# Gate, up and down of a quantized feed-forward for two row tiles at once, by seven block products in place of eight

## The diff under test

- Gate and up are computed for two tiles of rows at once, in four chunks of 1024 columns, each by seven block products (4 matmuls each for gate and for up) with sums of quarter blocks: 224 matmuls for two tiles. The blocks of the activations are summed by VectorE (`x_sums`); partial results are copied out of PSUM by ScalarE and added to by VectorE.
- The eight stored blocks (four of the weights, one copied sum or difference each of `t1` to `t4`) of all three weight matrices are written in the second attention stage: GpSimd makes four fp8 operations of 128x512 for each of 48 groups of two pieces. The sums at the start of the feed-forward part are gone.
- Gate and up no longer lie whole in SBUF. The first chunk, the first block of the others and three blocks of down do; the rest streams through a ring of seven units of 512 KB: 18 units for gate and up and 8 for down for every two tiles.
- The residual goes out to HBM and comes back (`spill`, `reload`). GpSimd takes three of the four products gate x up of a chunk, the normalization and rounding of the next tiles and two sums of down.
- Two tiles, not one, are projected in the end of attention. The rounding of the last tiles lies beside the last product but one, into a buffer of its own.

```diff
-    w8_scr = dscr("w8_scr", [2, 128, 32768], FP8)
-    wd_scr = dscr("wd_scr", [7, 128, 4096], BF16)
+    gu_scr = dscr("gu_scr", [4, 8, 128, 2048], BF16)
+    wd_scr = dscr("wd_scr", [8, 128, 4096], BF16)
+    x2_scr = dscr("x2_scr", [NTILE, 128, E], F32)
...
+    combined_at, stored_at = {}, {}
+    for m in range(48):
+        kind, q = group(m)
+        x = 8 + 20 * (2 * m + 1) // 3
+        combined_at[x + 6] = m
+        stored_at[x + 11] = m
+
+    def combine_blocks(engine, own, b11, b12, b21, b22, t1, t2, t3, t4,
+                       done):
+
+        own.count(engine.tensor_tensor(t1, b12, b11, ALU.subtract,
+                                       saturate=False))
+        own.count(engine.tensor_tensor(t3, b22, b12, ALU.subtract,
+                                       saturate=False))
+        own.settle(engine)
+        own.count(engine.tensor_tensor(t2, b22, t1, ALU.subtract,
+                                       saturate=False))
+        own.settle(engine)
+        engine.tensor_tensor(t4, b21, t2, ALU.subtract,
+                             saturate=False).then_inc(done, 1)
...
             @blk.gpsimd
...
+                        need(gpsimd, t_T, combined)
                         need(gpsimd, a_wo, wos)
                         q_evict(gpsimd, 8 * P + m, P, m % 2, m // 2)
...
+                    if s == 1 and x in combined_at:
+                        m = combined_at[x]
+                        gpsimd.wait_ge(t_q, 2 * m + 2)
+                        combine_blocks(
+                            gpsimd, gown,
+                            *(w8[m % 3][:, 512 * b:512 * (b + 1)]
+                              for b in (0, 1, 2, 3, 4, 5, 6, 7)), t_T)
+                        combined += 1
...
-    products7 = (("A11", 0, 0, 0, True), ("A12", 1, 1, 2, True),
-                 ("S2", 0, 2, 5, False), ("S3", 1, None, None, True),
-                 ("S1", 0, 3, 4, False), ("A22", 1, 4, 6, False),
-                 ("S4", 0, 5, 3, False))
+    products7 = (("A11", 0, True, 0), ("A12", 1, True, 2),
+                 ("S2", 0, False, 5), ("S3", 1, True, 6),
+                 ("S1", 0, False, 4), ("A22", 1, False, 7),
+                 ("S4", 0, False, 3))
+    phases = [("GU", 0)]
+    for p in range(1, NP2):
+        phases += [("GU", p), ("D", p - 1)]
+    phases += [("D", LAST)]
+    ring = []
+    for kind, p in phases:
+        if kind == "GU":
+            ring += [("GU", p, n, i) for n in range(1, 4)
+                     for i in range(1, 7)]
+        else:
+            ring += [("D", p, i, h) for i in range(2, 6) for h in range(2)]
...
+            def gate_up(p):
+                for n in range(4):
+                    u = 4 * p + n
+                    for i, (name, y, first, blk_) in enumerate(products7):
...
+                        for w in range(2):
+                            if i == 0:
+                                need(tensor, w_add[w], 3 * u)
+                            elif i == 1:
+                                need(tensor, (f_silu, f_last)[w],
+                                     (4, 1)[w] * u)
+                            elif i == 2:
+                                tensor.wait_ge(w_copy[w], 3 * u + 1)
+                            elif i == 3:
+                                tensor.wait_ge(w_add[w], 3 * u + 1)
+                            elif i == 4:
+                                tensor.wait_ge(w_copy[w], 3 * u + 2)
+                            elif i == 5:
+                                tensor.wait_ge(w_copy[w], 3 * u + 3)
+                            else:
+                                tensor.wait_ge(w_add[w], 3 * u + 2)
+                            for j in range(4):
+                                a = 2048 * w + 512 * j
                                 mm = tensor.matmul(
+                                    out=bank_gu(w, (y + n) % 2),
+                                    lhsT=x_block(name, j),
+                                    rhs=weights[:, a:a + 512],
+                                    start=(first and j == 0), stop=(j == 3),
+                                    skip_group_check=not first)
+                            mm.then_inc(w_ps[w], 1)
+                    if n < 2 and p < LAST:
+                        project(2 * p + 2 + n)
```

More of the change, by code:

```diff
@@ new lines, in build_program, with statistics @@
+    xq = [even[:, 12288 + 2048 * e:14336 + 2048 * e].bitcast(F16)
+          for e in range(2)]
+    xqT = h2[:].bitcast(F16)
+    def statistics(vector, t, halves):
+        e, st, mv_ = t % 2, fst[:, 0:12], fmv[:, 8 * (t % 2):8 * (t % 2) + 2]
+        for f in halves:
+            vown.count(vector.bn_stats(
+                out=fst[:, 6 * f:6 * f + 6],
+                in_=xt[e][:, 512 * f:512 * (f + 1)]))
+        if 1 in halves:
+            vown.settle(vector)
+            vector.bn_aggr(out=mv_, in_=st).then_inc(f_var, 1)
@@ L718, in quantized @@
[L718 to L732, removed]
-            op0=ALU.subtract).then_inc(f_xq, 1)
@@ L736, in build_program, with inverse_root @@
-    ffn_load = {584: 0, 602: 1, 614: 2, 626: 3}
-    ffn_load.update({638 + 4 * i: 4 + i for i in range(5)})
+        scalar.activation(
+            out=fmv[:, 8 * e + 3:8 * e + 4],
+            in_=fmv[:, 8 * e + 1:8 * e + 2], func=AF.Sqrt,
+            bias=epsc[:, 0:1]).then_inc(f_std, 1)
+    def inverse_root(vector, t):
+        e = t % 2
+        vector.wait_ge(f_std, t + 1)
+        vector.reciprocal(fmv[:, 8 * e + 2:8 * e + 3],
+                          fmv[:, 8 * e + 3:8 * e + 4]).then_inc(f_rs, 1)
@@ new lines, in quantized, with transpose_xq @@
+    def quantized(engine, own, t):
+        e = t % 2
+        engine.wait_ge(f_xs, t + 1)
+        own.count(engine.tensor_scalar(
+            out=xt[e][:], in0=xt[e][:], scalar1=fmv[:, 8 * e + 7:8 * e + 8],
+            scalar2=MAGIC, op0=ALU.mult, op1=ALU.add))
+        own.settle(engine)
+        need(engine, f_xqT[e], 16 * (t // 2))
+        engine.tensor_scalar(
+            out=xq[e][:], in0=xt[e][:], scalar1=MAGIC, scalar2=None,
+            op0=ALU.subtract).then_inc(f_xq, 1)
+    def transpose_xq(sync, t):
+        e = t % 2
+        sync.wait_ge(f_xq, t + 1)
+        sync.dma_start_transpose(
+            out=xqT[:, 1024 * e:1024 * (e + 1)].rearrange(
+                "p (k t) -> p k t", k=8),
+            in_=xq[e][:]).then_inc(f_xqT[e], 16)
@@ L739, in load_ffn_weights, with spill @@
+    def spill(sync, t):
+        need(sync, f_x2, t - 1)
+        if t < 2:
+            sync.wait_ge(f_first, 2 * t + 2)
+        sync.dma_start(out=x2_scr[t], in_=xt[t % 2][:]).then_inc(
+            f_spill[t % 2], 16)
+    ffn_load = {584: 0, 602: 1, 618: 2, 634: 3}
     def load_ffn_weights(sync, i):
@@ new lines, in build_program, with gu_weights @@
+    ring_index = {unit: m for m, unit in enumerate(ring)}
+    resident0 = {0: 0, 2: 1, 3: 2, 4: 3, 5: 4, 6: 5, 7: 6}
+    resident_d = {0: 8192, 2: 16384, 3: 24576}
+    def gu_weights(p, n, i):
+        unit = ("GU", p, n, i)
+        if unit in ring_index:
+            a = 4096 * (ring_index[unit] % NRING)
+            return wring[:, a:a + 4096]
+        r = resident0[products7[i][3]] if n == 0 else 6 + n
+        w = (w8g, w8u)[r // 8]
+        return w[:, 4096 * (r % 8):4096 * (r % 8 + 1)]
@@ L1442, in _, with store, reload @@
-            store(NTILE - 1, NTILE - 1)
-            store(NTILE - 2, NTILE)
+            def store(p, e):
+                s, i = divmod(2 * p + e, NST)
+                sync.wait_ge(f_o, 2 * p + 2 - e)
+                sync.dma_start(out=out_d[s, 128 * i:128 * i + 128, :],
+                               in_=osb[:, E * e:E * (e + 1)]).then_inc(
+                                   f_out[e], 16)
+            def reload(p, e):
+                need(sync, f_out[e], 16 * p)
+                sync.wait_ge(f_spill[e], 16 * (p + 1))
+                sync.dma_start(out=osb[:, E * e:E * (e + 1)],
+                               in_=x2_scr[2 * p + e]).then_inc(
+                                   f_back[e], 16)
@@ new lines, in transpose_product @@
+            def transpose_product(p):
+                need(sync, d_ps, 7 * (p if p < LAST else 0))
+                gT, _ = d_operand(p)
+                for e in range(2):
+                    for Q in range(4):
+                        sync.wait_ge(f_q, 8 * p + max(
+                            4 if p == LAST else 0, 4 * e + Q + 1))
+                        a = INNER * e + 1024 * Q
+                        sync.dma_start_transpose(
+                            out=gT[:, a:a + 1024].rearrange(
+                                "p (c n) -> p c n", c=8),
+                            in_=gupq[:, a:a + 1024]).then_inc(
+                                f_gT[4 * e + Q], 16)
@@ new lines, in _ @@
+            load_tile(2)
+            load_tile(3)
+            sync.dma_start(
+                out=w8g[:, 28672:32768].bitcast(BF16),
+                in_=gu_scr[1, 0]).then_inc(f_chunk_in, 16)
+            sync.dma_start(
```

(258 more changed lines are left out.)

726 lines of the change are left out of this document (318 added, 408 removed).

## What the kernel has to compute

```python
def _bitlinear(x, w):
    return jnp.einsum('bsi,oi->bso', _act_quant(x), _weight_quant(w))

x = x + attention(_layernorm(x))      # H = 16, T = 2048, E = 1024, per sequence
n = _layernorm(x)
gate = jax.nn.silu(_bitlinear(n, w_gate))   # 1024 -> 4096
up   = _bitlinear(n, w_up)                  # 1024 -> 4096
out  = x + _bitlinear(gate * up, w_down)    # 4096 -> 1024
```

## Baseline

| | before |
|---|---|
| median of 3 runs (lowest to highest) | 2700.73 us (2695.88 to 2703.68) |
| the profiled execution | 2702.91 us |
| its span, slowest core (all cores) | 2701.4 us (2685.2 to 2701.4) |
| PE busy | 2497.1 us, 92% |
| DVE busy | 1822.0 us, 67% |
| ACT busy | 1411.8 us, 52% |
| POOL busy | 643.0 us, 24% |
| DMA | 383.94 MB, mean 142 GB/s |

### Profiler output for the unedited kernel

The page is one execution under the profiler, slowest core; times in us unless marked ns, Lnnn a source line. Parts: engine busy times, 40 slices in busy tenths (PEclk is TensorE's granted clock), DMA queues, the critical chain, the costliest instruction groups (busy, mean ns, idle before and its releaser), DMA issues.

```text
span 2701.4 us, 56625 instructions; the slowest of 8 cores (2685.2 to 2701.4 us)
## 1 busy us (share of the span) xinstructions
PE 2497.1 (92%) x16322; PEld 1255.4 (46%) x16322; DVE 1822.0 (67%) x3298; ACT 1411.8 (52%) x2203; POOL 643.0 (24%) x1076
## 2 busy tenths in 40 slices
PE   3899899898999999997989999999999999999996
PEld 1355555554455555554434444444444444444442
DVE  4798898885488888885776555655556555665553
ACT  1588888897488888886323223322223223323231
POOL 3444444440466666651220000000000000000000
PEclk9899999999899999998989999999999999999998
DMA  9566465567155555558443555346444455345543
GB/s 243 133 161 173 133 171 158 137 148 141 58 153 142 144 142 143 127 154 221 136 141 104 153 156 154 97 110 168 146 131 107 136 156 156 106 106 164 152 125 101
DMA packets 416645, 383.94 MB, mean 142 GB/s; under 512 B 313696, under 2 KB 361952, under 8 KB 403424
## 3 DMA queue, kind: packets, MB, share of 16 engines
q1 hardware_dynamic: 402816, 281.75, 41.9%
q10 hardware_dynamic: 13536, 98.57, 11.0%
HBM read 274.34 MB, written 47.19 MB: 119 GB/s over the span
## 4 chain that ended last, share of the span: by engine, by line
PE 50%; DVE 1%; issue 0%; SPq 0%; DMA 0%; ACT 0%; DVEq 0%; ACTq 0%
PE S L1476 32%; PE S L1517 14%; PE S L1454 4%; SPq L1435 0%; DVE gup L1615 0%; ACT gup L1545 0%; DVE h L702 0%; DVE mx L1618 0%; DMA even<-a_scr 0%; DVE gupq L1646 0%; DMA gqT<-gupq 0%; DVE fmv L706 0%; DVE asum L1363 0%; DVE asum L1360 0%; DVE wring L1365 0%
## 5 line engine op out<-in xcount | busy, mean ns | idle before, releaser
L1048 DVE TENSOR_REDUCE nmx<-S 128x1 f32<-128x512 f32 (+3 forms) x1280 | 725.7, 604 | 85.9 <-PE S L925 34.5
L1163 ACT ACTIVATE PT<-S 128x512 bf16<-128x512 f32 (+1 forms) x1152 | 605.3, 576 | 116.4 <-PE S L945 67.0
L1476 PE MATMUL S<-w8u,even 128*128 128x512 fp8e4 x2048 | 468.0, 382 | 9.7 <-DVE gup L1615 9.7
L1476 PE MATMUL S<-w8g,even 128*128 128x512 fp8e4 x2048 | 464.9, 380 | 6.7 <-PEq L802 6.6
L1575 ACT ACTIVATE gates<-S,fg 128x1024 f32<-128x1024 f32 x128 | 142.3, 1112 | 561.8 <-PE S L1476 561.4
L221 PE MATMUL S<-w8g,w8u 128*128 128x512 bf16 x1024 | 347.0, 381 | 1.5 <-DVE h L236 1.2
L984 PEld LDWEIGHTS S<-V,PT 128*128 128x128 bf16 x4352 | 251.5, 98 | 182.6 <-issue 48.1
L1615 DVE TENSOR_TENSOR gup<-S,gates 128x1024 f32<-128x1024 f32 x128 | 156.6, 1223 | 262.8 <-PE S L1476 254.8
L984 PE MATMUL S<-V,PT 128*128 128x65 bf16 x4352 | 299.0, 194 | 24.5 <-DVE oS L1078 23.0
L1476 PEld LDWEIGHTS S<-w8u,even 128*128 128x128 bf16 x2048 | 201.5, 98 | 255.7 <-issue 17.4
L1476 PEld LDWEIGHTS S<-w8g,even 128*128 128x128 bf16 x2048 | 200.7, 98 | 250.1 <-issue 10.4
(11 more groups left out here) (144 smaller groups left out, 3038.1 us busy)
## 6 DMA issues: line engine op xcount, KB each, us to landing
wring<-wd_scr ACTq DMA_DIRECT2D x94, 1024.0 KB, 6.8
wr<-wgT SPq DMA_DIRECT2D x64, 512.0 KB, 6.1
wr<-wuT SPq DMA_DIRECT2D x64, 512.0 KB, 5.3
wr<-wdT SPq DMA_DIRECT2D x64, 512.0 KB, 5.9
w8u<-wqp SPq DMA_DIRECT2D x16, 1024.0 KB, 8.8
out<-osb SPq DMA_DIRECT2D x32, 512.0 KB, 3.4
xb<-x SPq DMA_DIRECT2D x16, 512.0 KB, 6.0
a_scr<-oS SPq DMA_DIRECT2D x128, 64.0 KB, 3.0
```

The lines of the kernel that those rows point to most:

```text
L1048: vector.tensor_reduce(out=nmx[U % 2][:, a:a + 1], in_=bank(n % 3, w), axis=AX.X, op=ALU.max, negate=True).then_inc(m_max, 1)
L1163: scalar.activation(out=PT[:, a:a + w], in_=slot(r, 0, w), func=AF.Exp).then_inc(slot_free, 1)
L1476: mm = tensor.matmul(out=ps[:, 512 * n:512 * (n + 1)], lhsT=xqT[t % 2][:, 128 * k: 128 * k + 128], rhs=wsb[:, a:a + 512], start=(k == 0), ...
```

## Measured

Slower: a run takes 2.3% more time than it did.

The changed kernel takes 2757.7 us (median of 4 runs, 2750.41 to 2786.72); the kernel before took 2702.06 us in the same runs. The ratio is 1.023, 95% interval 1.0153 to 1.0307: slower, where 2670 us were forecast. The profiled execution of the changed kernel took 2762.37 us, its slowest core 2760.8 us (all cores 2729.2 to 2760.8).

A forecast was written before the change was run, and what follows sets the result against it. The prediction took TensorE to bound the feed-forward part and GpSimd the second attention stage: 2701 - 111 - 10 + 65 + 12 + 14 = about 2670 us, 8 times in 10 between 2605 and 2735.

The forecast's parts named there:

- 512 matmuls fewer save 111 us in the feed-forward part: Feed-forward part, bounded by TensorE: 32 of 400 matmuls fewer for every two tiles, 512 in all, saving 111 us.
- the forecast's terms for it: Feed-forward part: 111 us saved on matmuls and 10 at the end, against 12 lost at the start and 14 for the ring.
- GpSimd, not TensorE, sets the second attention stage: Second attention stage: TensorE waits in order for GpSimd's queries and maxima, about 9 us more for each of seven pairs.
- 75 to 78 us for a pair of heads, 65 us in the stage: Second attention stage: GpSimd needs 75 to 78 us for a pair, lengthening the stage by 65 us with the tail.
- The forecast's terms for a pair: GpSimd, second attention stage: 41.5 us already busy, 4 us small waits, 26 us for six groups of four, 3 us gaps.
- The end gains 10 us: Last 52 us, TensorE working 29: the last tiles' rounding now lies beside a product, saving 10 us.
- 12 us at the start: Feed-forward start: rounding after the first two tiles has no product to hide behind, ring and resident blocks load together; 12 us lost.
- 14 us for a ring whose DMA engines are nearly 90% busy: Feed-forward weight streaming: the ring's lead bridges most of the load on nearly 90% busy DMA engines; 14 us lost.
- The strongest way to the other side, both prices larger: GpSimd at 82 us a pair (100 us in the stage), ring short 48 us: about 2740 us; slower given 0.25.

## Afterwards

### Why the prediction was wrong

The main cause of the outcome is that the sums of the weight blocks stand on GpSimd in the second attention stage. They lengthen it by 133 us: with them left out gate and up start at 1284.8 us in place of 1418.2 us, and the kernel's ratio to the one before is 0.9706 (0.9595 to 0.9818) and not 1.023. They cost in two ways, of 56 and 77 us. First, GpSimd makes the four sums in a row of 4.7 us, the next rounding comes late, ScalarE stands in order before the Sign that needs it, and the exponentials behind it free TensorE's slots late: with the Sign, the sums and the store six steps later and GpSimd's work unchanged, ScalarE's wait for the rounding falls from 78.9 to 18.2 us in the stretch from 767 to 1169 us, and gate and up start 56 us earlier (1362.2 us), and the kernel's ratio is 1.0011 (0.9974 to 1.0048). Second, the amount of work: what is left above the kernel without sums, 77 us, falls to 10 us when the sums are half as wide. With half the sums and the Sign where the change has it, gate and up start 45 us later than with the Sign late (1339.6 and 1294.9 us), so the first way costs also where GpSimd has time left.

Point by point:

- **512 matmuls fewer save 111 us in the feed-forward part.** Right. From 1900 to 2600 us TensorE is busy over 99% with one matmul in 217 ns; the part as a whole is 80.5 us shorter from slowest core to slowest core and 105 us on core 3 (1318.2 against 1423.1 us), where the forecast's terms for it come to 95 us.
- **GpSimd, not TensorE, sets the second attention stage.** Right of the engine, wrong of the path. The forecast had TensorE wait for GpSimd's queries and maxima; in the change as made it waits from 767 to 1169 us for the maxima 2.5 us and for exponentials of ScalarE 72.5 us, and these stand behind a Sign that waits for GpSimd. Only with the Sign late does TensorE wait for the maxima (36.7 us). That each of 24 operations in a pair of heads takes about 1.07 us held (1.096 us). The Trainium skill, "GPSIMD Engine Reference", section "Engine selection", puts GpSimd at about half of VectorE's speed for elementwise work with two inputs. The trace of the kernel before agrees for fp8: the same sums of 1024 columns took 2.00 to 2.23 us on GpSimd and 1.22 us on VectorE. For f16 the measurement decides, 4.07 us beside 1.22 us for 2048 columns, which is more than three times as long.
- **75 to 78 us for a pair of heads, 65 us in the stage.** This is the step that failed: the stage grew by 140 us. The larger piece of the miss is a term that the forecast did not have, the order of ScalarE, which holds exponentials back behind a late Sign: 56 of the 140 us, and 86.1 us for a pair in the changed kernel. The other 84 us (1362.2 against 1278.3 us, with the Sign late) stand where 65 were forecast. There a pair takes 80.4 us, of which GpSimd is busy 84% (56.4 of 67 us, mean of five stretches from 767 to 1102 us); that leaves over 12 us of idle time a pair, where 7 were estimated for the small waits between dependent operations, and its longest waits there are for its own earlier operations. The forecast's terms for a pair (41.5, 4, 26 and 3 us) add up to 74.5 us, under the 75 to 78 that it went on with. Beside it, the granted clock, in such a stretch a mean of times at 2.4 and at 1.2 GHz, fell to 0.90 where it had been 1.00, after waits of TensorE: soon after one of 2.32 us, matmuls of 512 columns take 0.62 us for some 3 us, and then 0.38. No run separates what that costs. An estimate: in the five stretches TensorE is busy 114 ns for each matmul and was 103 ns before, which makes up to 7 of the 19 us that a pair takes longer.
- **The end gains 10 us.** It gained nothing. Before, TensorE waited once, 18.3 us, for the last sums. Now it waits 12.3 us for the transposes of the last product and 5.3 us for a sum that GpSimd makes in 4.07 us where VectorE took 1.22: the rounding moved beside a product, but its transposes still came late, and the slower sum took the rest of the gain.
- **12 us at the start.** Sized too high in the difference. TensorE waits 22.6 us at the start of the feed-forward part (10.2 for transposed rows, 5.3 for a weight block, 4.3 for the stage's end, 2.8 for a copy), but it had waited 19.3 us there before.
- **14 us for a ring whose DMA engines are nearly 90% busy.** About right in size. They are more than 93% busy on the slowest core; the slowest core waited for the ring once, 10.3 us, other waits were short, and core 3 did not wait for it at all. From 1500 to 1900 us, around that wait, the slowest core has 98 matmuls fewer on record than core 3 (1750 and 1848), 21 of the 24 us that it lacks against it. Core 7 lacks as much and waited only 0.4 us for the ring; there TensorE waited 9.5 us for sums of VectorE, and in one such case VectorE itself had stood 7.3 us for a row that a DMA transposes. That the full DMA engines cost both cores their 24 us is likely and not shown; why these two cores was not found.
- **The strongest way to the other side, both prices larger.** Only one was. The stage price was 140 us, 133 of them by the sums, more than the 100 us named there; the ring's was 10 us of waits, at most some 24 us with what followed, and not 48.

### What to carry to other kernels

Before work goes to an idle engine, price it twice: by its amount, with what dependent operations wait for one another (over 12 us in 80 here), and by the longest row of it that can stand before something another engine needs. Follow that something one engine further, since an engine that takes its list in order hands the delay on to work which has nothing to do with it; here the consumer, set six steps later with the row itself, took 56 us off. An engine 62% busy in small dependent pieces was full at 84%, so it had some 22% to give and not 38%.

### What the runs showed of the hardware

Operations of GpSimd on one tensor and scalars differ in cost by more than three times. Over 1024 columns, a multiplication and an addition take 1.12 us, a single subtraction 2.77 us, and a subtraction and a multiplication 3.78 us (instruction, count, shortest, median and longest in ns):

```profile
L796 POOL TENSOR_SCALAR even<-even,fmv x30: 1112/1122/1140, 1468.1 to 2607.2; 128x1024 f32<-128x1024 f32 x30
...
L801 POOL TENSOR_SCALAR even<-even x30: 2772/2773/2777, 1469.5 to 2608.6; 128x1024 f16<-128x1024 f32 x30
...
L764 POOL TENSOR_SCALAR even<-even,fmv x30: 3781/3782/3782, 1456.2 to 2595.8; 128x1024 f32<-128x1024 f32 x30
```

In the attention part of both kernels the same normalization is written as an addition of the negated mean and a multiplication, and takes 1.19 to 1.20 us for as many columns (f32 to bf16). With two tensors this difference is not seen: an addition and a subtraction of 128x2048 f16 take 4.07 us each. No run changes the arithmetic alone, and the runs do not say how much of the difference is the form of the instruction and how much the type of the output (the 2.77 us write f16).

An fp8 operation of GpSimd on two tensors takes 0.64 us for 256 columns, 1.10 for 512 and 2.0 to 2.2 for 1024. From the first two, an estimate: some 0.18 us fixed and 1.8 ns for each column.

The DMA engines moved 257 to 261 GB/s on each of the eight cores for 1100 us, busy 89 to 96% of it, while TensorE waited 1 to 16 us of that time; the kernel before moved 135 GB/s from 1400 to 2600 us.
